# dt and dt*x spread over the states by DMA from DRAM instead of by matmuls, in a Mamba and mixture-of-experts block

**Profile.** One profiled execution on the slowest core, in us unless ns is written; L12 is line 12 of the kernel. 1 busy time (PEld: TensorE's weight loads), 2 busy tenths in 40 slices (PEclk: granted clock), 3 DMA queues, 4 the chain that ended last, 5 costly groups with the idle time before them and its releaser, 6 DMA issues.

```text
span 7505.4 us, 74364 instructions
## 1 busy us (share of the span) xinstructions
PE 5868.6 (78%) x16770; PEld 1932.6 (26%) x16770; DVE 5951.6 (79%) x7348; ACT 4258.2 (57%) x6348; POOL 4192.8 (56%) x3684
## 2 busy tenths in 40 slices
PE   4788777788778777777787777877878777778778
PEld 1122222222222222222222222222222222222223
DVE  6888778877887877788778877778787788887783
ACT  4565555655555655556555555555565555555554
POOL 3665555655565655556555655556565555555561
PEclk7789989988989998889888889988998888898889
DMA  1000000000000000000000000000000000000000
GB/s 49 23 20 20 18 24 21 21 24 20 16 23 22 21 20 16 25 21 21 25 20 16 21 24 21 20 16 23 23 21 20 16 26 21 20 22 23 16 19 13
DMA packets 144310, 159.82 MB, mean 21 GB/s; under 512 B 27584, under 2 KB 127040, under 8 KB 143704
## 3 DMA queue, kind: packets, MB, share of 16 engines
q1 hardware_dynamic: 143960, 156.77, 8.0%
HBM read 39.22 MB, written 16.78 MB: 7 GB/s over the span
## 4 chain that ended last, share of the span: by engine, by line
DVE 35%; PE 30%; issue 24%; ACT 9%; DVEq 2%; DMA 0%; SPq 0%; POOL 0%; ACTq 0%
PE ga L370 17%; DVE pb L785 11%; DVE h L813 7%; PE gd L390 3%; PE py L362 3%; ACT h L593 2%; DVE xcs L826 2%; PE pa L352 2%; PE gd L433 2%; DVE hc L819 2%; PE pb L349 2%; DVE v L844 1%; ACT L730 1%; DVE za L892 1%; DVE xn_s L875 1%
## 5 line engine op out<-in xcount | busy, mean ns | idle before, releaser
L968 POOL TENSOR_TENSOR h<-h,cs 128x511 f32<-128x511 f32 x2048 | 3075.7, 1503 | 2421.7 <-DVE h L813 2421.2
L813 DVE TENSOR_TENSOR_SCAN h<-h,state,pb 128x512 f32<-128x512 f32 x2048 | 2621.2, 1280 | 476.0 <-DVE pb L785 348.8
L593 ACT ACTIVATE h<-pa,small_s 128x512 f32<-128x512 f32 x2048 | 1407.8, 687 | 2092.1 <-PE pa L352 1464.1
L785 DVE TENSOR_TENSOR pb<-pb,bs 128x512 f32<-128x512 f32 x2048 | 1402.8, 685 | 145.2 <-PE pb L349 145.2
L349 PE MATMUL pb<-pd,sel_s 96*128 96x512 bf16 x2048 | 853.0, 416 | 726.9 <-DVE h L813 703.2
L370 PE MATMUL ga<-tn_s,w_s 128*128 128x512 f32 x2048 | 998.5, 621 | 89.5 <-ACT halo L688 53.0
L390 PE MATMUL gd<-hc,w_s 128*128 128x512 f32 x2048 | 1050.8, 623 | 16.4 <-DVE hc L819 16.3
L352 PE MATMUL pa<-pd,sel_s 96*128 96x512 bf16 x2048 | 852.4, 416 | 255.0 <-ACT h L593 253.8
L362 PE MATMUL py<-h,red_s 128*32 128x512 f32 x4096 | 642.7, 704 | 34.4 <-POOL h L974 34.4
L349 PEld LDWEIGHTS pb<-pd,sel_s 96*128 96x128 bf16 x2048 | 203.5, 99 | 1750.0 <-DVE h L813 1428.4
L370 PEld LDWEIGHTS ga<-tn_s,w_s 128*128 128x128 f32 x2048 | 379.3, 196 | 629.6 <-issue 408.6
(11 more groups left out here) (145 smaller groups left out, 7757.6 us busy)
## 6 DMA issues: line engine op xcount, KB each, us to landing
pd<-hi_s SPq DMA_DIRECT2D x512, 64.0 KB, 2.0
pd<-mid_s SPq DMA_DIRECT2D x512, 64.0 KB, 2.0
pd<-lo_s SPq DMA_DIRECT2D x512, 64.0 KB, 2.0
xn_s<-in_x SPq DMA_DIRECT2D x32, 512.0 KB, 4.9
x_s<-in_x SPq DMA_DIRECT2D x32, 512.0 KB, 3.6
out_y<-fin_s SPq DMA_DIRECT2D x64, 256.0 KB, 2.0
w_s<-in_w SPq DMA_DIRECT2D x2, 2048.0 KB
wf_s<-in_wf SPq DMA_DIRECT2D x1, 256.0 KB
```

Source lines behind the costliest of these rows:

```text
L593: f(h[:, n % RING, :], pa[:], ACT.Exp, scale=col("A", group(u)[2])).then_inc(sem["exp"], 1)
L785: tt(pb[n % 3][:], pb[n % 3][:], bs[:, c % 2, :], ALU.mult).then_inc(sem["bx"], 1)
L813: nc.vector.tensor_tensor_scan(h[:, n % RING, :], h[:, n % RING, :], pb[n % 3][:], state_at(i % PER_IMAGE, n), ALU.mult, ALU.add).then_inc ...
L968: tt(h[:, n % RING, 0:T - 1], h[:, n % RING, 0:T - 1], cs[:, c % 2, 0:T - 1], ALU.mult)
```

**Timings so far.**

| quantity | value |
|---|---|
| time, median of 2 runs | 7,505.85 us (7,502.42 to 7,509.29) |
| profiled execution: its own time, its span | 7,507.58 us, 7,505.4 us |
| DVE busy | 5,951.6 us (79%) |
| PE busy | 5,868.6 us (78%) |
| ACT busy | 4,258.2 us (57%) |
| POOL busy | 4,192.8 us (56%) |
| DMA, moved in all | 159.82 MB, mean 21 GB/s |
| granted TensorE clock, mean | 0.889 |
| chain that ended last, by engine | DVE 35%, PE 30%, issue 24%, ACT 9% |

**Reference program.**

```python
dt = softplus(x_dbl[..., :RK] @ W_dt.T + b_dt)
Bm, Cm = x_dbl[..., RK:RK + NS], x_dbl[..., RK + NS:]
A = -exp(A_log)
a = exp(dt[..., None] * A)                              # per channel and state
bx = dt[..., None] * Bm[:, :, None, :] * xc[..., None]
def step(h, inp):
    a_t, b_t, c_t = inp
    h = a_t * h + b_t
    y = einsum('bdn,bn->bd', h, c_t)
    return (h, y)
```

**Change tried.** v2 is no longer split. It is written to a scratch in DRAM (`spill`, two halves in turn), and for each two units one DMA reads 8 channel rows of dt and dt*x, 8 KB each, and writes them 16 times, to 128 partitions of `dd` (1 MB; 4 slots). The rows of a unit are ordered by state first, channel second. ACT takes the exponential from `dd` into `pa`, now four PSUM banks; POOL multiplies dt*x in `dd` by B, two units at once and two pairs ahead; DVE scans in place in `pa` and then multiplies two units by C from `pa` into the ring `hy`, which PE sums as before. The last states of a pair are saved by ACT, ahead of the exponentials that use these banks again.

```diff
 # SP
+                def load(c, j):
+                    q, r, _ = group(2 * j)
+                    rows = spill[c % 2, r, :, q:q + 2].rearrange("d q w t -> d (q w t)")
+                    to = dd[:, j % SLOTS].rearrange("p q w t -> p (q w t)")
+                    sp.dma_start(to, rows.unsqueeze(0).to_broadcast([NS, JU, 4 * T])).then_inc(sem[f"load{j % SLOTS}"], 16)
                 for c in range(CH):
                     if c == 2:
                         store(1)
+                    if on(0, i):
+                        for j in range(SLOTS):
+                            sp.wait_ge(*after("scan", i, (c, 2 * j + 1)))
+                            load(c, j + SLOTS)
                     if on(prep(c), i):
                         cn = (c + 1) % CH
-                        for k, what in enumerate(("hi", "mid", "lo")):
-                            sp.wait_ge(*after(what, i, c))
-                            for q in range(4):
-                                sp.dma_start(pd[cn % 2][32 * k:32 * k + 32, :, q, :],
-                                             part[k][32 * q:32 * q + 32, :, :]).then_inc(sem[f"shuffle{cn % 2}{q}"], 16)
+                        sp.wait_ge(*after("dtx", i, c))
+                        sp.dma_start(spill[cn % 2].rearrange("r d q w t -> q (r d) (w t)"), v2[:].rearrange("p w t -> p (w t)")).then_inc(sem[f"spilt{cn % 2}"], 16)
+                        sp.wait_ge(*after(f"spilt{cn % 2}", i, c))
+                        sp.sem_inc(unheeded, 1)
+                        for j in range(SLOTS):
+                            sp.wait_ge(*after("scan", i, (c, 2 * (j + SLOTS) + 1)))
+                            load(cn, j)
 # PE
-                def bcast(c, u):
...
-                    mm(pb[n % 3][:], sel_s[:, r, :], pd[c % 2][:, 1, q, :], start=True, stop=True).then_inc(sem["bcast_b"], 1)
...
-                    mm(pa[:], sel_s[:, r, :], pd[c % 2][:, 0, q, :], start=True, stop=True).then_inc(sem["bcast_a"], 1)
                 def reduce(c, k):
-                    pe.wait_ge(*after("prod", i, (c, k)))
+                    pe.wait_ge(*after("hc_mul", i, (c, 2 * k + 1)))
 # ACT
+                def save(c, j, lag):
+                    start = ((i - lag) % PER_IMAGE + 1) * N_UNITS + c * UNITS + 2 * j
+                    to = state[:, start:start + 2] if isinstance(i, int) else state[:, bass.ds(start, 2)]
+                    f(to, pa[:, 2 * j % 4:2 * j % 4 + 2, T - 1], ACT.Copy).then_inc(sem["saved"], 1)
                 def exp(c, u):
-                    f(h[:, n % RING, :], pa[:], ACT.Exp, scale=col("A", group(u)[2])).then_inc(sem["exp"], 1)
+                    act.wait_ge(*load_after(i, c, u // 2, 1))
+                    f(pa[:, u % 4, :], dd[:, u // 2 % SLOTS, u % 2, 0, :], ACT.Exp, scale=col("A", group(u)[2])).then_inc(sem["exp"], 1)
...
+                        if u % 2 == 0 and (c or u) and on(0, i):
+                            was = (c, u // 2 - 1) if u else (c - 1, PAIRS - 1)
+                            act.wait_ge(*after("hc_mul", i, was))
+                            save(*was, 0)
+                            act.wait_ge(*after("saved", i, was))
+                        if u + 2 < UNITS:
+                            if on(0, i):
                                 exp(c, u + 2)
+                        elif on(0 if c + 1 < CH else -1, i):
+                            exp((c + 1) % CH, u + 2 - UNITS)
-                            f(part[0][:], v2[:], ACT.Copy).then_inc(sem["hi"], 1)
-                                f(part[1][:], v2[:], ACT.Copy).then_inc(sem["mid"], 1)
 # DVE
-                    tt(pb[n % 3][:], pb[n % 3][:], bs[:, c % 2, :], ALU.mult).then_inc(sem["bx"], 1)
+                    dve.wait_ge(*after("scan", i, (c, 2 * j + 1)))
+                    at = 2 * j % RING
+                    tt(hy[:, at:at + 2, :], pa[:, 2 * j % 4:2 * j % 4 + 2, :],
+                       cs[:, c % 2, :].unsqueeze(1).to_broadcast([P, 2, T]), ALU.mult).then_inc(sem["hc_mul"], 1)
-                            nc.vector.tensor_tensor_scan(h[:, n % RING, :], h[:, n % RING, :], pb[n % 3][:], state_at(i % PER_IMAGE, n),
-                                                         ALU.mult, ALU.add).then_inc(sem["scan"], 1)
+                            nc.vector.tensor_tensor_scan(pa[:, u % 4, :], pa[:, u % 4, :], dd[:, u // 2 % SLOTS, u % 2, 1, :],
+                                                         state_at(i % PER_IMAGE, n), ALU.mult, ALU.add).then_inc(sem["scan"], 1)
-                                tt(v2[:], v2[:], part[0][:], ALU.subtract).then_inc(sem["rest"], 1)
-                        tt(part[2][:], v2[:], part[1][:], ALU.subtract).then_inc(sem["lo"], 1)
 # POOL
-                            tt(h[:, n % RING, 0:T - 1], h[:, n % RING, 0:T - 1], cs[:, c % 2, 0:T - 1], ALU.mult)
+                def drive(c, j):
...
+                    pool.wait_ge(*load_after(i, c, j, AHEAD))
+                    at = dd[:, j % SLOTS, :, 1, :]
+                    tt(at, at, bs[:, c % 2, :].unsqueeze(1).to_broadcast([P, 2, T]), ALU.mult).then_inc(sem["bx"], 1)
```

More of the change, by code:

```diff
@@ L76 @@
 _four = [((c, k), 0) for c in range(CH) for k in range(UNITS // 4)]
+PAIRS = UNITS // 2
+SLOTS = 4
+AHEAD = 2
+_two = [((c, j), 0) for c in range(CH) for j in range(PAIRS)]
+_ahead = [((c, j), 0) for c in range(CH) for j in range(PAIRS) if c or j >= AHEAD] + [((0, j), -1) for j in range(AHEAD)]
+_exp = [((c, u), 0) for c in range(CH) for u in range(UNITS) if c or u >= 2] + [((0, u), -1) for u in range(2)]
+_saved = [((CH - 1, PAIRS - 1), 1)] + [(k, 0) for k, _ in _two[:-1]]
 _pairs = [(0, 1), (2, 0)]
@@ L104 @@
 EVENTS = dict(
-    bcast_a=_unit, bcast_b=_unit, reduced=_four, ga_full=_ga, gd_full=_gd,
-    ga_evac=_ga, exp=_unit, halo=_prep_in, neg_exp=_prep, ln_g=_prep, gate=_prep,
+    reduced=_four, ga_full=_ga, gd_full=_gd,
+    ga_evac=_ga, exp=_exp, saved=_saved, halo=_prep_in, neg_exp=_prep, ln_g=_prep, gate=_prep,
     ln_o=[(0, 1)], gate_o=[(0, 1)], rstd=_pairs, rstd_h=[(0, -1)], rstd_t=[(0, 1)], sp_exp=_prep, sp_ln=_prep,
-    hi=_prep, mid=_prep, yn_aff=_pairs, skip_in=[(0, 0), (1, 0)], tail_sq=[(0, 1)], head_sq=[(0, -1)],
+    yn_aff=_pairs, skip_in=[(0, 0), (1, 0)], tail_sq=[(0, 1)], head_sq=[(0, -1)],
     xs=[(0, -1)], topk_exp=[(0, 1)], late_gelu=[(e, 1) for e in range(4, 8)],
-    gd_evac=_gd, weighted=[(e, 2) for e in range(4, 8)], bx=_unit, scan=_unit, conv=[((c, k), lag) for c, lag in _prep_in for k in range(KC - 1)],
+    gd_evac=_gd, weighted=[(e, 2) for e in range(4, 8)], scan=_unit, hc_mul=_two, conv=[((c, k), lag) for c, lag in _prep_in for k in range(KC - 1)],
     yd=_chunk, cap=_prep, cap_o=[(0, 1)], sp_max=_prep, sp_round=_prep, xc=_prep, sp_sum=_prep, dt=_prep,
-    rest=_prep, lo=_prep, centred=[(0, 1)], centred_h=[(0, -1)], o=[(0, 1)], x1=[(0, 1)], tn=[(0, 1)], xn=[(0, -1)], topk=[(k, 1) for k in range(TOPK_STEPS)],
-    saved=_four, prod=_four, yg=_chunk, zs=_prep, sp_err=_prep, dtx=_prep, yn=_pairs, fin=[(0, 1)],
+    centred=[(0, 1)], centred_h=[(0, -1)], o=[(0, 1)], x1=[(0, 1)], tn=[(0, 1)], xn=[(0, -1)], topk=[(k, 1) for k in range(TOPK_STEPS)],
+    bx=_ahead, yg=_chunk, zs=_prep, sp_err=_prep, dtx=_prep, yn=_pairs, fin=[(0, 1)],
     xt=[(0, -1)], xr=[(0, 1)], stored=[(0, 2), (1, 2)],
-    **{f"shuffle{p}{q}": [((c, k), lag) for c, lag in _prep if (c + 1) % 2 == p for k in range(PARTS)] for p in range(2) for q in range(4)},
+    **{f"spilt{p}": [(c, lag) for c, lag in _prep if (c + 1) % 2 == p] for p in range(2)},
+    **{f"load{s}": [((c, j), 0) for c in range(CH) for j in (s, s + SLOTS) if c or j >= SLOTS] + [((0, s), -1)] for s in range(SLOTS)},
 )
-DMA_COUNTED = ("xt", "xr", "stored") + tuple(f"shuffle{p}{q}" for p in range(2) for q in range(4))
+DMA_COUNTED = ("xt", "xr", "stored") + tuple(f"spilt{p}" for p in range(2)) + tuple(f"load{s}" for s in range(SLOTS))
 FIRST, LAST = -1, TILES + 1
@@ L178, in build @@
 def build(nc, x, small, wx, wz, wdtl, wdtr, wb, wc, wo, wf1, wf2, wout, w1, w2, b2, router,
-          mean256, mean64, red, iota, sel, sele, ident, out):
+          mean256, mean64, red, iota, sele, ident, spill, out):
     with ExitStack() as ctx:
@@ L206, in build @@
         red_s, iota_s = sb("red_s", [P, 4, 32]), sb("iota_s", [P, 4, NE])
-        sel_s = sb("sel_s", [PARTS * 32, 4, P], BF16)
         sele_s, ident_s = sb("sele_s", [PARTS * NE, NE, P], BF16), sb("ident_s", [P, P], BF16)
@@ L228, in build @@
         v2 = sb("v2", [P, 2, T])
-        part = [sb(n, [P, 2, T], BF16) for n in ("hi_s", "mid_s", "lo_s")]
-        pd = [sb(f"pd{k}", [PARTS * 32, 2, 4, T], BF16) for k in range(2)]
-        h = sb("h", [P, RING, T])
+        dd = sb("dd", [P, SLOTS, 2, 2, T])
+        hy = sb("hy", [P, RING, T])
         yg = sb("yg_s", [P, 2, T])
@@ L245, in build @@
         combT, combTf = sb("combT", [PARTS * NE, T], BF16), sb("combTf", [PARTS * NE, T])
-        pa, pb = bank("pa"), [bank(f"pb{k}") for k in range(3)]
+        pa = ctx.enter_context(nc.psum_tensor("pa", [P, 4, T], F32))
```

(107 more changed lines are left out.)

**Estimate beforehand.** VectorE was taken to bound the kernel where the change acts; 955 us off its chain, less 300 us taken back, from 7,505.85 us gave 6,850 us, range 6,500 to 7,300 (faster 0.76, within 2% 0.07, slower 0.17).

**After the run.** Slower: a run takes 20.6% more time than it did.

The kernel became slower: 9,050.86 us, median of 2 runs (9,042.64 to 9,059.09), against 7,505.85 us before; ratio 1.2058, 95% interval 1.2006 to 1.2111, or 1,545 us more.

The account below looks back on a forecast made before the run.

Parts of the forecast that it names:

- 300 us allowance: Taken back from the 955 us: final reduction waited for, ScalarE's saves, first load after dt and write, third-chunk loads behind a store.
- a chunk's first 1 MB load must follow dt, the write to DRAM and the read: At chunk starts: one of four costs sharing the 300 us taken back, with no size of its own.
- would take 4.0 us against some 6.6 us: Loads: 1 MB at about 260 GB/s takes 4.0 us, against some 6.6 us per pair of units.
- The strongest other side: Loads costing twice 3.6 us per 1 MB, or copies hindering each other: loads 7,370 us, kernel about 7,900; slower overall 0.17.
- 955 us: Total saving on VectorE's chain, from multiply, scan and multiply waits, split and broadcast wait, before 300 us is taken back.
- waits of the scan and the multiply: Inside a chunk: the scan's 348.8 us wait goes; the multiply's wait comes once per pair, 175 us less.
- the split's own wait: At a chunk's end, VectorE's wait for the middle bf16 part of dt goes, 144.5 us.
- the wider multiply: VectorE's 2,048 multiplies (1,403 us) become 1,024 of double width at 1,209 ns, 1,238 us: 165 us less.
- the split: At a chunk's end, VectorE's subtractions splitting dt into three bf16 parts go, 168 and 157 us; 470 us with the wait.
- keeps its amount, 3,076 us, and stays off the path: GpSimd's multiply: busy time unchanged at 3,076 us and not on the path that sets the kernel's time.
- loads standing behind a store in the third chunk: In the third chunk, loads stand behind a store waiting for VectorE's sixth unit; one of four costs within 300 us.

**Why the prediction was wrong.**

The prediction was 6,850 us (6,500 to 7,300), faster; the kernel took 9,050.86 us.

- The main cause is a new chain at each chunk's start, and the prediction sized it far too low. The prediction had it in one clause of a 300 us allowance: "a chunk's first 1 MB load must follow dt, the write to DRAM and the read". With the loads freed from that dependence (each chunk then scans the dt and dt*x of the group before), and the same bytes, the same write and ScalarE's order as it was, the kernel took 7,419 us: the chain cost 1,632 us, 12.7 us at each of 128 chunk starts, more than the whole loss of 1,545 us. That step failed: the 300 us for four things held this one at a fraction of what it measured.
- Two things made the chain that long. The write of 512 KB, one DMA with an outer dimension of 4, took 10.0 us with the 16 DMA engines 18% busy; as four DMAs of 32 rows it took 3.6 us, and the kernel 8,175 us. And ScalarE's order exposed it: the next chunk's first exponential stood in its list ahead of the copies for the convolution, so the end work of the old chunk waited for data of the new one. With the two exponentials moved behind that work the kernel took 8,336 us, with both edits 7,819 us. The prediction did not look at where in ScalarE's list the new wait stood.
- The forecast that a load of 1 MB "would take 4.0 us against some 6.6 us" of VectorE's work per pair of units was near as a rate: loads that follow each other came 4.8 us apart. But it is no latency: the first load of a chunk took about 7 us from issue to use, in series with the write. The strongest other side, that the loads' bytes bound the kernel, is not what happened: the queue was 57.8% busy, half the bytes still left 8,345 us, and all of them without the dependence 7,419 us.
- The prediction took 955 us off "VectorE's chain": half of that as waits of the scan and the multiply and as the split's own wait, half as busy time. The waits of the scan and the multiply did go (by 315 and 104 us), and so did the split and its wait. But VectorE's busy time, which these terms put at 5,461 us (5,952 less 165 for the wider multiply and 325 for the split), came out at 6,020 us. The false step was that GpSimd's multiply "keeps its amount, 3,076 us, and stays off the path". It took 2,481 us, in instructions of 2.4 us instead of 1.5, but these now start when a load lands and no longer when VectorE's scan is done, so VectorE's instructions on SBUF data start beside them and are held until they end. With GpSimd's multiply cut in halves, on top of both edits, VectorE's busy time fell by 309 us, of which the kernel kept 124 us. The rest of what VectorE's busy time lay above the forecast was not taken apart.
- The mean granted TensorE clock fell from 0.889 to 0.769. It does not explain the loss: in the run without the dependence it was still only 0.822, and that kernel was 1.2% faster than the one before. What the lower clock itself costs was not measured.

What stays open: even without the chain the gain was 1.2% in one run, not the 9% forecast. The held VectorE instructions account for a part. Waits of VectorE that stayed or grew there stand in the trace (333 us at the experts' product, 338 us for the sum over the states, 171 us for ScalarE at the cap of dt); which of them a further edit would turn into time was not tried. The last of these is one that the prediction named, loads standing behind a store in the third chunk: in a stretch of that run the load was issued 0.5 us behind the store, ScalarE stood 6.3 us for it, and VectorE 4.9 us behind ScalarE. At some 5 us in each of 32 tiles this would make most of the 171 us (an estimate from that stretch).

**What to carry to other kernels.**

When a broadcast through the PE becomes one through DRAM, write out the whole latency from the last producer to the first consumer (compute, write, wait, load, first use), with the latency and not the rate of each transfer, and set it against the work that is left to cover it. Then follow every in-order list to the place where the new wait stands: a wait placed early for the next chunk stops all that is behind it, even work that needs nothing from it. An elementwise instruction on GpSimd can be paid for also by VectorE: ask what releases it, and whether VectorE's instructions on SBUF data then start before it or beside it.

**What the runs showed of the hardware.**

A DMA whose access pattern has an outer dimension of 4 was moved by few engines: 512 KB in 10.0 us, 51 GB/s, DMA share 0.18, with 4 closing packets of 4 bytes; four DMAs with 32 rows outermost moved the same in 3.6 us, issuing included, with 16 closing packets each. The Trainium skill, "DMA: Bandwidth & Descriptors", section "Rules for kernel authors", says that an outermost dimension of c < 16 confines a DMA to at most c engines; the share of 0.18, below 4 of 16, agrees, and so do the 4 closing packets.

A VectorE instruction with all its operands in SBUF can be held until the GpSimd instruction beside it ends. From the timelines of the kernel after, first GpSimd, then VectorE:

```profile
4097.12 2.36 POOL L978 TENSOR_TENSOR dd<-dd,bs 128x1024 f32<-128x1024 f32 x1 [2.42 <-DMA dd<-spill]
```

```profile
4097.49 2.27 DVE L849 TENSOR_SCALAR za<-ge 128x512 f32<-128x512 f32 x1 [0.18 <-ACT ge L661]
```

GpSimd ends at 4099.48, VectorE at 4099.76. Of the 128 such VectorE instructions in that kernel 103 start while a GpSimd instruction runs, and 100 of these end 0.27 to 0.29 us after it; the other 25 take 0.41 us. What counts is which of the two starts first. In the kernel before, the same VectorE instruction comes right behind a scan whose end also releases GpSimd's multiply. First VectorE, then GpSimd:

```profile
3444.65 0.40 DVE L833 TENSOR_SCALAR za<-ge 128x512 f32<-128x512 f32 x1
```

```profile
3444.81 1.36 POOL L968 TENSOR_TENSOR h<-h,cs 128x511 f32<-128x511 f32 x1 [0.63 <-DVE h L813]
```

There 125 of 128 start ahead of GpSimd's multiply and are not held. The mean is 410 ns in the kernel before, 1,939 ns after, and 789 ns with GpSimd's instruction cut in halves, where an instruction is held only to the end of a half. The scan and the multiply by C, each with an input in PSUM, stayed at 1,277 to 1,279 and 1,218 to 1,219 ns in all runs of the new kernel. The Trainium skill, "GPSIMD Engine Reference", section "Specifications", names contention with VectorE instructions in a two-port mode or with two SBUF inputs. The trace agrees that the two engines get in each other's way. The VectorE instruction shown here has a single SBUF input, and whether it is in a two-port mode no run shows.
